# Two more dense tiles in layers 0 and 2 of a graph network, with a retimed slot schedule

### What does this kernel compute?

```python
# layer 0
h = jnp.maximum(_layernorm(x, axis=-1), 0.0)
h0 = h @ W0
e = (h0 @ a1)[:, None] + (h0 @ a2)[None, :]
e = jnp.where(e > 0, e, 0.2 * e)
x = x + elu(softmax(jnp.where(adj > 0, e, NEG), axis=1) @ h0)
# layer 1
h1 = relu(layernorm(x)) @ W1
valid = (adj > 0) & (h1.sum(axis=1) != 0)[None, :]
att = jnp.where(valid, softmax(jnp.where(valid, leaky_relu(s_i + s_j), NEG)), 0.0)
attention = jnp.where(att >= 1e-4, att, 0.0) * valid.sum(axis=1)[:, None]
attention = jnp.where((att.max(axis=1) > 1e-4)[:, None], attention, 0.0)
x = x + elu(h1 + attention @ h1)
# layer 2
h2 = relu(layernorm(x))
x = x + softmax(leaky_relu(s_i + s_j) + where(adj > 0, 0, -1e9), axis=1) @ h2
# layer 3
h3 = relu(layernorm(x))
x = x + max_over_neighbours(h3)
```

### Which lines change?

Layers 0 and 2 take 18 dense tiles instead of 16; layer 1 keeps 12. The steps of a gathered tile (exponentials, weighing, aggregation, residual, norm, transposition, product, mark, store) get later slots; those of a dense tile likewise. A chunk's matmul on TensorE and its first activation on ScalarE are issued as far ahead as the three score banks allow, instead of a fixed one or two slots ahead. GpSimd issues six gathers of unit u, then the scatters of rows up to those of gathered tile u - 3 (before: all gathers of unit u, then up to u - 2), then the rest of the gathers.

```diff
-    ND = (16, 12, 16)
+    ND = (18, 12, 18)
...
     SLOTS_A_UNIT = 6
+    FIRST = 6
     LATER = (3, 10, 3)
...
-    pace = [16 * (ND[l] + 0.85) / (last_unit_slot(l) - LATER[l] - 5) for l in range(3)]
+    pace = [16 * (ND[l] + 0.85) / (last_unit_slot(l) - LATER[l] - 4) for l in range(3)]
...
-        return k if k % SLOTS_A_UNIT in (4, 5, 0) else k + (4 - k) % SLOTS_A_UNIT
+        return k if k % SLOTS_A_UNIT in (5, 0, 1) else k + (5 - k) % SLOTS_A_UNIT
...
-    slots_of = [max(last_unit_slot(l) + 3, input_slot(l, ND[l] - 1) + 7) for l in range(3)]
+    slots_of = [max(last_unit_slot(l) + 7, input_slot(l, ND[l] - 1) + 10) for l in range(3)]
+    chunks_to = [[sum(len(chunks_in[l].get(j, ())) for j in range(k)) for k in range(slots_of[l] + 2)] for l in range(3)]
+    BANKS = 3
+
+    def banked(l, k):
+
+        last = CHUNKS * ND[l]
+        return range(min(last, chunks_to[l][k - 1] + BANKS) if k else 0, min(last, chunks_to[l][k] + BANKS))
...
+            if k % SLOTS_A_UNIT == 5 and k < last_unit_slot(l):
+                rows.append(("gathered", k // SLOTS_A_UNIT))
             if k in inputs_in[l]:
                 rows.append(("wide", inputs_in[l][k]))
-            if k % SLOTS_A_UNIT == 2 and k < last_unit_slot(l):
-                rows.append(("gathered", k // SLOTS_A_UNIT))
...
# GpSimd
-                        gather(Gathered(l, u))
+                        x_ = Gathered(l, u)
+                        gather(x_, range(min(FIRST, x_.cap)))
+                        upto = row_no[l]["gathered", u - 3] + 1 if u > 2 else 0
+                        for y_ in order[out_to:upto]:
+                            scatter(y_)
+                        out_to = max(out_to, upto)
+                        gather(x_, range(FIRST, x_.cap))
                         for a in range(ND[l]):
                             if code_at[a] == u:
...
                                 gather_codes(Wide(l, a))
-                        upto = row_no[l]["gathered", u - 2] + 1 if u > 1 else 0
-                        for x_ in order[out_to:upto]:
-                            scatter(x_)
-                        out_to = max(out_to, upto)
...
# ScalarE, a slot
-                    for x_ in (row_at(l, k, 8), wide_at(l, k, 6)):
+                    steep(l, k)
+                    if row_at(l, k, 1):
+                        probabilities(row_at(l, k, 1))
+                    for x_ in (row_at(l, k, 4), wide_at(l, k, 1)):
+                        if x_:
+                            row_exp(x_)
+                    for x_ in (row_at(l, k, 6), wide_at(l, k, 3)):
+                        if x_:
+                            node_act_rstd(act, x_.b, x_.m)
+                    for x_ in (row_at(l, k, 9), wide_at(l, k, 6)):
+                        if x_:
+                            row_turned(x_)
+                    for x_ in (row_at(l, k, 10), wide_at(l, k, 7)):
+                        if x_:
+                            row_product(x_)
+                    for x_ in (row_at(l, k, 8), wide_at(l, k, 5)):
+                        if x_:
+                            row_features(x_)
+                    for x_ in (row_at(l, k, 12), wide_at(l, k, 9)):
                         if x_:
                             keep_row(x_)
-                    steep(l, k + 1)
-                    if row_at(l, k, 0):
-                        probabilities(row_at(l, k, 0))
-                    for x_ in (row_at(l, k, 6), wide_at(l, k, 4)):
-                        if x_:
-                            row_product(x_)
-                    for x_ in (row_at(l, k, 5), wide_at(l, k, 3)):
-                        if x_:
-                            row_turned(x_)
                     exponentials(l, k)
                     if l == 1:
                         signs(l, k)
                     copies(l, k)
-                    for x_ in (row_at(l, k, 2), wide_at(l, k, 0)):
-                        if x_:
-                            row_exp(x_)
-                    for x_ in (row_at(l, k, 3), wide_at(l, k, 1)):
-                        if x_:
-                            node_act_rstd(act, x_.b, x_.m)
-                    for x_ in (row_at(l, k, 4), wide_at(l, k, 2)):
-                        if x_:
-                            row_features(x_)
...
# TensorE, a slot
-                    hide_and_add(l, k + 2)
-                    for x_ in (row_at(l, k, 6), wide_at(l, k, 4)):
+                    hide_and_add(l, k)
+                    for x_ in (row_at(l, k, 10), wide_at(l, k, 7)):
                         if x_:
                             row_multiply(x_)
-                    for x_ in (row_at(l, k, 5), wide_at(l, k, 3)):
+                    for x_ in (row_at(l, k, 9), wide_at(l, k, 6)):
                         if x_:
                             row_transpose(x_)
                     multiply(l, k - 1)
...
# VectorE, a slot
-                if wide_at(l, k, 0):
-                    wide_input(wide_at(l, k, 0))
                 if row_at(l, k, 0):
                     attention(row_at(l, k, 0))
                 score(l, k)
                 if l == 1:
                     threshold(l, k + 1)
-                for x_ in (row_at(l, k, 3), wide_at(l, k, 0 if l == 2 else 1)):
-                    if x_ and x_.b == WIDE:
-                        residual(x_, acc_ps, wide_factor(x_))
-                        if l == 2:
-                            nc.vector.sem_inc(sums_read, 1)
-                    elif x_:
-                        residual(x_, agg[:], rsum[:])
-                for x_ in (row_at(l, k, 7), wide_at(l, k, 5)):
+                if row_at(l, k, 5):
+                    residual(row_at(l, k, 5), agg[:], rsum[:])
+                done = wide_at(l, k, 0)
+                if done:
+                    wide_input(done)
+                done = wide_at(l, k, 0 if l == 2 else 2)
+                if done:
+                    residual(done, acc_ps, wide_factor(done))
+                    if l == 2:
+                        nc.vector.sem_inc(sums_read, 1)
+                for x_ in (row_at(l, k, 11), wide_at(l, k, 8)):
                     if x_:
                         mark(x_)
-                if row_at(l, k, 1):
-                    weigh(row_at(l, k, 1))
-                if row_at(l, k, 2):
-                    aggregate(row_at(l, k, 2))
-                for x_ in (row_at(l, k, 4), wide_at(l, k, 2)):
+                for x_ in (row_at(l, k, 7), wide_at(l, k, 4)):
                     if x_:
                         normalise(x_)
+                if row_at(l, k, 2):
+                    weigh(row_at(l, k, 2))
+                if row_at(l, k, 3):
+                    aggregate(row_at(l, k, 3))
```

More of the change, by code:

```diff
@@ L693, in mark_unattendable @@
             dve.wait_ge(row_done, rows_after(1, t))
+            at_least(dve, tflag_done, t)
             nc.vector.tensor_scalar(hzero[:], hsum[:, b:b + 1], 0.0, FAR, ALU.is_equal, ALU.mult).then_inc(hzero_done, 1)
@@ L783, in _ @@
                     for k in range(slots_of[l]):
-                        done = wide_at(l, k, 1)
+                        done = wide_at(l, k, 2)
                         if done and done.a + 1 < ND[l]:
@@ L787, in _ @@
                             load_row(Wide(l, done.a + 1), row_in)
-                        before = row_at(l, k, 2)
+                        before = row_at(l, k, 3)
                         if before and before.u + 3 < NS[l]:
@@ L791, in _ @@
                             load_own(Gathered(l, before.u + 3))
-                        before = row_at(l, k, 3)
+                        before = row_at(l, k, 5)
                         if before and before.u + 2 < NS[l]:
@@ L864, in scatter, with gather @@
                                                  new[:, b, F:XW], None).then_inc(tab_out[b], 16)
-                def gather(x_):
+                def gather(x_, slots):
                     at_least(pool, agg_done, x_.s - 2)
-                    for k in range(x_.cap):
+                    for k in slots:
                         nc.gpsimd.indirect_dma_start(
@@ L1071, in steep @@
                 def steep(l, k):
-                    for a, c in chunks_in[l].get(k, ()):
-                        x_ = Wide(l, a)
+                    for n in banked(l, k):
+                        x_, c = Wide(l, n // CHUNKS), n % CHUNKS
                         n = CHUNKS * x_.d + c
@@ L1077, in steep @@
                         at_least(act, w_turned, QUADS * (x_.d - 2) + c + 1)
-                        nc.scalar.activation(scores[x_.o][:, c * GRP:(c + 1) * GRP], z_ps[n % 3], ACT.Relu,
+                        nc.scalar.activation(scores[x_.o][:, c * GRP:(c + 1) * GRP], z_ps[n % BANKS], ACT.Relu,
                                              scale=1.0 / SLOPE - 1.0).then_inc(relu_ready, 1)
@@ L1140, in _ @@
                     nc.scalar.activation(ts[:, 0, :], banks[0:T, 7, 0:P], ACT.Copy).then_inc(w_tT_sb, 1)
-                    steep(l, 0)
                     for k in range(slots_of[l]):
@@ L1210, in hide_and_add @@
```

(15 more changed lines are left out.)

### What did one profiled run look like?

One profiled execution on the slowest core, in us unless ns is written; L12 is line 12 of the kernel. 1 busy time (PEld: TensorE's weight loads), 2 busy tenths in 40 slices (PEclk: granted clock), 3 DMA queues, 4 the chain that ended last, 5 costly groups with the idle time before them and its releaser, 6 DMA issues. The chain is left out here.

```text
span 5708.6 us, 51241 instructions
## 1 busy us (share of the span) xinstructions
PE 2272.2 (40%) x11409; PEld 1534.9 (27%) x11605; DVE 3316.2 (58%) x8619; ACT 2165.2 (38%) x4543; POOL 3555.3 (62%) x3677
## 2 busy tenths in 40 slices
PE   3333332176676734556565366767640000000000
PEld 1111110055454522434444244545430000000000
DVE  5888887377777747878787476666641121122122
ACT  6666663055555524455455144545530000000000
POOL 0000001777777767777777677777777777777776
PEclk7666665588888865767676578878875555555555
DMA  8888883533333343333333433333323222222222
GB/s 342 330 330 328 328 326 123 133 77 79 77 78 78 76 98 72 72 72 74 74 72 73 96 76 78 78 77 78 78 68 57 59 58 59 60 60 60 60 61 55
DMA packets 292751, 646.01 MB, mean 113 GB/s; under 512 B 88818, under 2 KB 214518, under 8 KB 284319
## 3 DMA queue, kind: packets, MB, share of 16 engines
q0 software_dynamic: 120064, 261.12, 21.1%
q1 hardware_dynamic: 126368, 335.60, 16.6%
q10 hardware_dynamic: 46088, 46.68, 2.4%
HBM read 569.26 MB, written 73.85 MB: 113 GB/s over the span
## 5 line engine op out<-in xcount | busy, mean ns | idle before, releaser
L870 POOL DMA_INDIRECT region<-table,region x2217 | 2164.1, 976 | 684.2 <-issue 676.8
L918 POOL DMA_INDIRECT region<-table,region x1073 | 1022.0, 952 | 328.8 <-issue 326.6
L1246 PE MATMUL banks<-region,eq_or_turned 128*128 128x128 f32 x5632 | 959.0, 326 | 346.3 <-ACT eq_or_turned L1107 278.8
L1246 PEld LDWEIGHTS banks<-region,eq_or_turned 128*128 128x128 f32 x5632 | 846.6, 232 | 490.6 <-ACT eq_or_turned L1107 431.4
L1685 DVE TENSOR_REDUCE agg<-region 128x128 f32<-128x2176 f32 (+15 forms) x64 | 265.6, 4151 | 1153.1 <-DMA region<-table,region 1153.1
L843 POOL DMA_INDIRECT sorted_records<-region,rank_u x64 | 63.9, 998 | 990.4 <-DVE rank_u L1452 971.2
L1107 ACT ACTIVATE eq_or_turned<-banks 128x512 f32<-128x512 f32 x704 | 413.5, 593 | 519.6 <-PE banks L1234 516.6
L1535 DVE TENSOR_REDUCE agg<-region 128x128 f32<-128x2176 f32 (+10 forms) x148 | 564.5, 3814 | 0.9
L1147 ACT ACTIVATE region<-row 128x128 f32<-128x128 f32 x64 | 19.8, 309 | 1394.3 <-DMA row<-kept 1394.3
L1234 PE MATMUL banks<-ident,region 128*128 128x128 f32 x2816 | 514.0, 320 | 49.8 <-DVE region L1626 49.6
L1602 DVE CUSTOM_DVE_ANT_0 region<-banks,region 128x512 f32<-128x512 f32 x704 | 480.6, 683 | 65.6 <-ACT region L1078 60.8
(11 more groups left out here) (181 smaller groups left out, 3290.3 us busy)
## 6 DMA issues: line engine op xcount, KB each, us to landing
region<-adj SPq DMA_DIRECT2D x64, 4096.0 KB, 12.7
region<-table,region POOLq DMA_INDIRECT x3290, 2.6
kept<-new ACTq DMA_DIRECT2D x192, 130.0 KB, 2.4
row<-kept SPq DMA_DIRECT2D x192, 130.0 KB, 2.1
codes<-row ACTq DMA_DIRECT2D x64, 256.0 KB, 7.4
region<-table SPq DMA_DIRECT2D x3, 4224.0 KB, 20.8
row<-sorted_records SPq DMA_DIRECT2D x64, 129.0 KB
region<-kept SPq DMA_DIRECT2D x100, 65.0 KB
```

The costliest lines, as they stand in the source:

```text
L870: nc.gpsimd.indirect_dma_start(gath[x_.g][:, k, :], None, table[x_.l], bass.IndirectOffsetOnAxis(idx_all[:, x_.n, k:k + 1], 0)).then_inc(g ...
L918: nc.gpsimd.indirect_dma_start(gath_last[n % 2][:, k, :], None, table[3], bass.IndirectOffsetOnAxis(idx_all[:, n, k:k + 1], 0)).then_inc(g ...
L1246: last = nc.tensor.matmul(acc_ps, w_eT[:, q % 2, j * P:(j + 1) * P], w_h[:, 4 * c + j, 0:F], start=(c == 0 and j == 0), stop=(c == QUADS - ...
```

### How fast was the old version?

| | before |
|---|---|
| time, median of three runs | 5707.68 us (5705.56 to 5711.87) |
| the profiled execution's own time | 5710.32 us |
| its span | 5708.6 us |
| GpSimd (POOL) busy | 3555.3 us, 62% |
| VectorE (DVE) busy | 3316.2 us, 58% |
| TensorE (PE) busy | 2272.2 us, 40% |
| ScalarE (ACT) busy | 2165.2 us, 38% |

### What was predicted before the run?

GpSimd, issuing indirect gathers one after another, was taken as the bound between about 1,064 and 4,243 us. Terms: -97.6 + 5 + 12 + 8 = about -73 us from 5707.7 us, giving 5635 us, range 5602 to 5688.

### Faster or slower?

New time over old: 0.9875, so faster.

The changed kernel takes 5637.03 us (median of four runs, 5630.89 to 5638.81) against 5706.62 us before on the same chip: a ratio of 0.9875, 95% interval 0.9857 to 0.9892, or 69.6 us less; the ranges of the two kernels lie far apart (before: 5705.06 to 5711.87). In the profiled executions the spans are 5637.1 us and 5708.6 us.

What follows compares the result with a forecast made beforehand.

Steps and rivals of the forecast that it cites:

- The bound and the price of a gather: Layers 0 to 2: GpSimd, issuing gathers back to back, is the bound; 76 fewer at 1.285 us each, -97.6 us.
- The other engines have room: Layers 0 and 2: TensorE rises to 71 and 77% busy, VectorE to about 75%, so GpSimd stays the bound.
- The code gathers: On GpSimd in layers 0 and 2: four more code gathers come in, about +5 us.
- The tails and the stalls of scatters: GpSimd waits: each layer's tail about 4 us longer, +12 us; scatters stalling at a layer's start or in layer 1, +8 us.
- The rival: Dense chain lags, VectorE falls behind gathers: GpSimd waits 3 us at 40 of 144 units, 120 us, about 5747 us; slower 0.09.

### Why the prediction came out right, and where its terms missed

The main cause of the outcome is the smaller number of gathers on GpSimd, the engine that bounds layers 0 to 2. Two more dense tiles, which need no gathers, in each of layers 0 and 2 take away 76 of 2217 gathers. Gathers and their gaps fell by 99.6 us in the trace, from 2848.3 to 2748.7 us, and the whole kernel by 69.6 us, from 5706.62 to 5637.03 us. The prediction had 5635 us; the mechanism and its main term held, and that the sum came within about 2 us is partly luck, as said below.

- **The bound and the price of a gather** held. The forecast was 76 gathers at 1.285 us, 97.6 us. That this is the cause and not the retiming was shown apart: the retiming without the tiles measured 5706.43 us against 5707.68 us, no difference. The tiles without the retiming, with the code gathers (one indirect DMA of a dense tile's adjacency words each) placed one unit later, measured 5615.58 us against 5707.29 us, 91.7 us less; 72 fewer DMAs (76 gathers less, 4 code gathers more) at 1.285 us make 92.5 us.
- **The other engines have room**: held. Over the whole of layer 0, TensorE went from 65 to 73% busy and VectorE from 71 to 74%; in layer 2 from 63 to 69% and from 64 to 69%. The forecast was for stretches of these layers. For the middle of layer 2 it was too high: 77% for TensorE and about 75% for VectorE, against 74% and 71% from 3300 to 3900 us. For layer 0 it had 71% for TensorE, from a stretch that ran 209 us into layer 1; from 1400 to 2000 us, in layer 0 alone, TensorE was 71% busy before and 79% after. VectorE still waits 442 us for gathered rows, down from 607 us, so GpSimd stays the bound.
- **The code gathers** were mis-sized: the term was +5 us, for four more of them, and measured +21.7 us. The wait ahead of them, which the sum put at nothing, grew from 10.4 to 28.2 us. A code gather is placed after a whole unit (the gathers of one tile) by a formula on the pace of the dense tiles; at 18 tiles the third tile's falls after unit 2 instead of unit 3, and GpSimd stood still for 11.6 us up to 1137 us, until VectorE, which reached that point at the same time as before, was done. With the code gathers one unit later the changed kernel took 5618.47 us instead of 5637.03 us, so these waits were on the path.
- **The tails and the stalls of scatters** were mis-sized the other way: the terms were +12 us for longer tails of the layers and +8 us for scatters that stall because they have less slack, and the scatters with their waits grew by 5.2 us in all. Their waits, without issue, went from 35.5 to 42.1 us and lie at the ends of layers; no scatter inside a layer waited longer than 0.31 us.
- The missed terms cancelled: 5 + 12 + 8 = 25 us were forecast as given back, and 21.7 + 5.2 = 26.9 us were. The total is as close as it is by that luck; the picture of where the waits would arise was wrong.
- **The rival**, that the dense chain falls behind the gathers and the kernel gets slower, did not come, not even on the old slots: there the two tiles alone took 5654.66 us. VectorE did lag more there: it waited 105.8 us for ScalarE's score activations, with the change 40.3 us, and GpSimd's waits before code gathers were 45.6 and 28.2 us. Their difference, 17.4 us, matches what the retiming gives in the result (5654.66 - 5637.03 = 17.6 us), and 5.4 us of it are three code gathers that the changed pace puts a unit later. With every code gather from a layer's third on one unit later, the old slots took 5615.58 us and the new ones 5618.47 us, though VectorE still waited 120.3 us for score activations on the old slots: beyond the code gathers, its lag cost no time that these runs show.

The price of a gather is the time that GpSimd spends on issuing it, not that of the data: gathers follow each other at 1.285 us, while each takes 2.6 us from issue to landing. The Trainium skill, page "Perfetto Trace Analysis", section "DMA Instruction — SWDGE (GPSIMD)", says that the profile shows the generation of descriptors and not the movement. The trace agrees, with 0.975 us busy and 2.6 us to landing.

### What carries over to other kernels?

Where one engine issues back to back and the others wait for it, count what it issues: time goes with the count, here 1.285 us for each indirect DMA, and work moved to engines with room was nearly free: two more dense tiles in two layers gave 91.7 of the 92.5 us that the count gives, once no code gather came too early. Then look at every in-order wait of that engine whose place was derived from a pace that the change moves: code gathers placed one unit too early cost 18.6 us here (5637.03 against 5618.47 us), as much as the whole retiming gave (17.6 us). A schedule change should also be timed without the change that it comes with: alone it was worth nothing (5706.43 against 5707.68 us), with the two tiles 17.6 us, and with the code gathers one unit later nothing again (5618.47 against 5615.58 us without it).

### What did the runs show of the hardware?

The price of an indirect gather hardly moved with the load on the other engines. In layers 0 to 2 its mean on GpSimd was 975 to 977 ns in all six kernels, though in layer 0 TensorE went from 666 us busy in 1027 us to 727 us in 997 us, and its mean granted clock from 0.80 to 0.82 of full speed. In layer 3, with nothing on TensorE, the mean is 953 ns after the change and 952 ns before, about 2% less:

```profile
L929 POOL DMA_INDIRECT region<-table,region x1073 | 1022.2, 953 | 328.8 <-issue 326.7
```

What makes these 2% was not tried. In 2133 of the 2141 gathers of layers 0 to 2 after the change the gap ahead is issue, at most 0.3 us long.
